# Layer 2's x^T by quadrant moves and 32x32 block transposes instead of TensorE transposes, in a two-layer graph attention kernel

## The chip, the cores and the metric

The kernel runs on one core of a Trainium2 chip. The metric is the device time of one execution in microseconds (us). TensorE is called PE in the profile, VectorE DVE, ScalarE ACT, GpSimd POOL and SyncE SP.

## What is computed

x is 2048 x 256, adj is a 2048 x 2048 matrix of zeros and ones, W_stack holds two 256 x 512 matrices. All are float32.

```python
def _gat_layer(x, W, adj):
    proj = x @ W
    Wh, Ws = jnp.split(proj, 2, axis=-1)
    scores = Wh @ Ws.T
    a = jax.nn.softmax(scores, axis=-1) * adj
    out = a @ Wh
    out = out + x
    return jax.nn.leaky_relu(out, NEG_SLOPE)
...
for l in range(2): x = _gat_layer(x, W_stack[l], adj)
x = _layernorm(x0 + x, axis=-1)
```

## The kernel before

The 2048 rows are 16 tiles of 128 (T = 16), and the columns of a score row are 4 banks of 512 (C = 4). The scores are computed as x (Wa Wb^T) x^T: `queries` makes y from the product matrix m and x^T ("keys"), and `score(l, s)` multiplies y of tile s with all keys. Each float32 operand is split into a high and a low part (`_hi`, `_lo`); scores take three products of the parts.

Layers are numbered l = 0 and 1 in the code; the text calls them layer 1 and layer 2. A layer runs in steps s = 0 to 15, one tile each, and tile s passes through the engines like this:

- PE: `score(l, s)`, four banks (L942 to L944), then `weigh(l, s-2)`: 16 high matmuls (L976) and 16 low ones (L988) of the transposed probabilities of tile s-2 with Wh.
- DVE, step s: `transpose_probs(s-2)` (four stream transposes of 128x512, L640), `maximum` of the four score banks (L601) with `add_values` and `leaky_relu` of tile s-3 between them (L655, L667), `negate_max` (L606), then `mask(s)`: four multiplications of the exponentials with adj (L623).
- ACT: the exponentials of the four banks (L456), the high parts of the transposed probabilities (`round_probsT`, L437), and one quarter of the quadrant moves (L471).
- POOL: the low parts (L292, L284) and the addition of x (L297).
- SP issues the DMAs. For each tile `move_quadrants(l, s)` issues 12 DMAs within SBUF (L219): after bank c of `mask(s)`, the 32-row quadrants a = 0, 1, 2 of that bank are copied from `probs` to `moved`. ACT issues the fourth. Together with the 32x32 block transposes of DVE this is the transposition of the probabilities. Then SP loads the 1 MB of adj for tile s+2 (L208), and in layer 2 it stores the output of tile s-4 (L225).

A mask of tile s writes `probs` again, so bank c of it waits for the moves of bank c of tile s-1. Score bank c of tile s+1 waits for bank c of `mask(s)`, because the exponentials lie in the score banks.

Each engine has its own order, written out by hand, and waits on semaphores. On SP it is, for a tile of layer 1's loop:

```python
with sp.Fori(2, T // 2 - 1) as u:
    for b in range(2):
        move_quadrants(l, 2 * u + b, b)
        load_adj(2 * u + b + 2, b)
```

x of layer 2 is written tile by tile by `leaky_relu` of layer 1 in DVE's step s = t + 3 (`x_all[:, 1, t, :]`, semaphore `x_next_ready`). For layer 2 its transpose is needed as keys. `transpose_x(l+1, u)` on PE transposes tiles 2u and 2u+1 (four 128x128 transposes with the identity, L884) into a bank of PSUM (`tp`), `keys_round` on ACT (L393) writes the high part and `keys_rest` on DVE (L581) the low part. Pairs 0 to 7 are transposed in the tail of layer 1 on PE: `score(15)`, pairs 0 and 1, `weigh(13)`, pairs 2 and 3, `weigh(14)`, pairs 4 and 5, `queries` 0 and 1 (L920 to L922), `weigh(15)`, pair 6, and further on pair 7.

Of the kernel before, what the change touches and what calls it, by code (L numbers as in the profile page):

```python
# [5 lines left out]
F32 = mybir.dt.float32  # L6
# [12 lines left out]
def gat_resnorm_kernel(nc: bass.Bass, x: bass.AP, adj: bass.AP, W: bass.AP, out: bass.AP):  # L19
# [9 lines left out]

    N, D = x.shape  # L30
# [7 lines left out]
    X_PARTS = [(0, 4), (4, 8), (8, T)]  # L38
    WARM_UP, STAY_WARM = 6, 3
# [5 lines left out]
    w_dram = W.rearrange("l (k p) c -> l p k c", p=P)  # L45
    w1_dram = W[1].rearrange("(n r) (j q c) -> q r j n c", r=BLK, q=A, c=BLK)

    with ExitStack() as ctx:
# [64 lines left out]
        xT_ready = sem("xT_ready")  # L113
        keys_hi_ready = sem("keys_hi_ready")
# [48 lines left out]

        m_halves = [scores[:, 0:2, 0:D], tp[:, 0, :].rearrange("p (k i) -> p k i", k=K)]

        def y_bank(n, f):
            return scores[:, 2 * (n % 2) + f, :]

# [29 lines left out]
        def _(sp):  # L198
# [23 lines left out]

            def store_out(t, b):
                sp.wait_ge(normed_ready, t + 1)
                sp.dma_start(out_dram[t], normed[:, b, :]).then_inc(out_stored[b], 16)  # L225
# [14 lines left out]
            for l in range(L):  # L240
# [4 lines left out]
                with sp.Fori(2, T // 2 - 1) as u:  # L245
                    for b in range(2):
                        move_quadrants(l, 2 * u + b, b)
                        load_adj(2 * u + b + 2, b)
                        if last:
                            store_out(2 * u + b - 4, b)  # L250
                for s in range(T - 2, T):
# [4 lines left out]
                    else:  # L256
                        load_adj(s + 2 - T, s % 2)
# [120 lines left out]
        def _(act):  # L378
            def wT_round(l, h):
# [5 lines left out]
                nc.scalar.copy(hi, by_k(wT_raw(l, h))).then_inc(wT_hi_ready, 1)  # L385
# [5 lines left out]
            def keys_round(l, u):  # L391
                act.wait_ge(xT_ready, l * U + u + 1)
                nc.scalar.copy(keys_hi[:, :, pair_cols(u)], by_k(tp[:, u % 2, :])).then_inc(keys_hi_ready, 1)  # L393
# [119 lines left out]
            for l in range(L):  # L513
# [25 lines left out]
                else:  # L539
# [8 lines left out]
                    for u in range(2, 6):  # L548
                        keys_round(l + 1, u)
                    step(l, T + 1, 1, split_next=False, scoring=False)  # L550
                    store_y(l + 1, 0)
                    store_y(l + 1, 1)
                    scale_pv_lo(l, T - 1, 1)
                    keys_round(l + 1, 6)
# [8 lines left out]
        def _(dve):  # L563
# [4 lines left out]
            def wT_rest(l, h):  # L568
                dve.wait_ge(wT_hi_ready, 2 * l + h + 1)
                hi, lo = wT(l, h)  # L570
                nc.vector.tensor_tensor(lo, by_k(wT_raw(l, h)), hi.bitcast(F32),
                                        ALU.subtract).then_inc(wT_split, 1)

# [5 lines left out]
            def keys_rest(l, u):  # L579
                dve.wait_ge(keys_hi_ready, l * U + u + 1)  # L580
                nc.vector.tensor_tensor(keys_lo[:, :, pair_cols(u)], by_k(tp[:, u % 2, :]),  # L581
                                        keys_hi[:, :, pair_cols(u)].bitcast(F32),
                                        ALU.subtract).then_inc(keys_split, 1)
# [121 lines left out]
            def step(l, s, b, values=True, finishing=True, scoring=True):  # L705
# [52 lines left out]
            for l in range(L):  # L758
# [10 lines left out]
                step(l, 3, 1)  # L769
                if last:  # L770
                    step(l, 4, 0)
                    step(l, 5, 1)
                with dve.Fori(3 if last else 2, T // 2 - 1) as u:
                    for b in range(2):
                        step(l, 2 * u + b, b)
                step(l, T - 2, 0)
# [19 lines left out]
                else:  # L796
# [15 lines left out]
                    for u in range(2, 6):  # L812
# [15 lines left out]
        def _(pe):  # L828
# [42 lines left out]
            def transpose_x(l, u):  # L871
# [6 lines left out]
                if l * U + u >= 2:  # L878
                    pe.wait_ge(keys_split, l * U + u - 1)
                if l > 0 and u == 0:  # L880
# [208 lines left out]
```

## Time and profile before

| what | value |
|---|---|
| time, median of 3 runs | 425.54 us (424.98 to 426.27) |
| time of the profiled execution | 425.95 us |
| its span in the profile | 423.9 us |
| PE busy | 416.0 us (98%) |
| DVE busy | 332.9 us (79%) |
| POOL busy | 236.1 us (56%) |
| ACT busy | 213.5 us (50%) |
| chain that ended last | PE 89%, DVE 4%, issue 2%, POOL 2% |

Busy time leaves out the issuing of DMAs, so SP has no share there; its issues are seen in a timeline. The chain is the work that ended last, followed back step by step. The profiled execution's time is 2.0 us above its span.

### The profile page before, as it was taken

The numbers are of one execution on the slowest core, as the hardware profiler recorded it, in microseconds if no ns is written. First come the engines' busy times: TensorE is split into PE (matmuls) and PEld (weight loads), VectorE is DVE, ScalarE is ACT, GpSimd is POOL, SyncE is SP. The second block draws the span as 40 slices with busy tenths as digits, with TensorE's granted clock in tenths as the row PEclk, the third lists the DMA queues.
The fourth block names the chain that finished last, engine by engine and source line by source line (L and its number), as shares of the span: only waits on it lengthen the run. The fifth ranks groups of instructions, "written<-read, shape, count | busy, mean of one in ns | idle before, by whom it ended". The sixth has DMA issues, their size and how long they took to land.

```text
span 423.9 us, 8232 instructions
## 1 busy us (share of the span) xinstructions
PE 416.0 (98%) x2217; PEld 360.0 (85%) x2217; DVE 332.9 (79%) x629; ACT 213.5 (50%) x507; POOL 236.1 (56%) x273
## 2 busy tenths in 40 slices
PE   8999999999999999999999999999999999999994
PEld 7988888888888888888989888888888888888894
DVE  3645989887888888888655589998898989899865
ACT  3533646555454545456443355564646555555560
POOL 2110257756565656665550016786868777777672
PEclk9999999999999999999999999999999999999998
DMA  7902767676666666665420067776766666666401
GB/s 249 244 28 55 207 202 209 200 199 192 198 191 198 188 197 188 192 194 171 113 87 0 24 199 225 202 209 197 218 207 205 196 209 189 211 182 215 141 12 37
DMA packets 37814, 71.86 MB, mean 170 GB/s; under 512 B 12960, under 2 KB 17824, under 8 KB 33696
## 3 DMA queue, kind: packets, MB, share of 16 engines
q1 hardware_dynamic: 31840, 63.47, 50.1%
q10 hardware_dynamic: 5952, 8.13, 7.4%
q8 instruction: 10, 0.16, 0.2%
q14 instruction: 12, 0.10, 0.1%
HBM read 36.96 MB, written 2.10 MB: 92 GB/s over the span
## 4 chain that ended last, share of the span: by engine, by line
PE 89%; DVE 4%; issue 2%; POOL 2%; ACT 1%; ACTq 1%; POOLq 0%; DVEq 0%
PE pv L976 26%; PE pv L988 13%; PE scores L942 13%; PE scores L943 13%; PE scores L944 13%; PE scores L922 2%; PE scores L920 2%; PE scores L921 2%; PE tp L884 2%; DVE bank_max L601 1%; POOL probsT_lo L292 1%; DVE probs L623 1%; PE pv L902 1%; PE tp L992 1%; ACT scores L456 1%
## 5 line engine op out<-in xcount | busy, mean ns | idle before, releaser
L292 POOL TENSOR_TENSOR probsT_lo<-probsT,probsT_hi 128x512 fp32r<-128x512 f32 x124 | 160.6, 1321 | 7.2 <-PE pv L988 4.1
L456 ACT ACTIVATE scores<-scores,neg_max 128x512 f32<-128x512 f32 x128 | 84.4, 659 | 98.5 <-DVE neg_max L606 98.5
L976 PE MATMUL pv<-wh,probsT_hi 128*128 128x512 f32 x496 | 117.8, 390 | 0.0
L976 PEld LDWEIGHTS pv<-wh,probsT_hi 128*128 128x128 f32 x496 | 92.9, 188 | 19.2
L623 DVE TENSOR_TENSOR probs<-scores,adj_sb 128x512 f32<-128x512 f32 x128 | 82.5, 685 | 25.7 <-ACT scores L456 25.7
L284 POOL TENSOR_TENSOR yT_lo<-yT,yT_hi 128x256 fp32r<-128x256 f32 x32 | 24.1, 753 | 140.2 <-ACT yT_hi L418 140.2
L942 PE MATMUL scores<-keys_hi,yT_hi 128*128 128x512 f32 x256 | 100.2, 391 | 0.6 <-DVE probs L623 0.6
L943 PE MATMUL scores<-keys_lo,yT_hi 128*128 128x512 f32 x256 | 100.0, 390 | 0.0
L944 PE MATMUL scores<-keys_hi,yT_lo 128*128 128x512 f32 x256 | 99.6, 389 | 0.0
L601 DVE TENSOR_REDUCE bank_max<-scores 128x1 f32<-128x512 f32 x128 | 86.6, 686 | 15.7 <-PE scores L944 14.3
L640 DVE STREAM_TRANSPOSE probsT<-moved 128x512 f32<-128x512 f32 x124 | 77.0, 678 | 0.1
L437 ACT CAST probsT_hi<-probsT 128x512 fp32r<-128x512 f32 x124 | 68.0, 618 | 2.5 <-DVE probsT L640 2.5
L988 PEld LDWEIGHTS pv<-wh,probsT_lo 128*128 128x128 f32 x512 | 65.6, 191 | 2.4
L988 PE MATMUL pv<-wh,probsT_lo 128*128 128x256 f32 x512 | 66.4, 283 | 0.0
L944 PEld LDWEIGHTS scores<-keys_hi,yT_lo 128*128 128x128 f32 x256 | 48.1, 188 | 10.3
L942 PEld LDWEIGHTS scores<-keys_hi,yT_hi 128*128 128x128 f32 x256 | 48.2, 188 | 10.0 <-issue 0.9
L943 PEld LDWEIGHTS scores<-keys_lo,yT_hi 128*128 128x128 f32 x256 | 48.2, 188 | 8.8
L418 ACT CAST yT_hi<-yT 128x256 fp32r (+1 forms) x32 | 13.0, 407 | 48.1 <-issue 29.1
L297 POOL TENSOR_TENSOR pv_lo<-pv_lo,x_all 128x256 f32<-128x256 f32 x31 | 23.0, 741 | 13.9 <-ACT pv_lo L426 13.8
L456 ACT ACTIVATION_READ_ACCUMULATOR scores<-scores,neg_max 128x1 f32 x128 | 26.1, 204 | 0.0
L426 ACT ACTIVATE pv_lo<-pv,inv_sum 128x256 f32<-128x256 f32 x31 | 14.6, 471 | 12.1 <-PE pv L988 9.8
L588 DVE TENSOR_TENSOR wh<-pv,wh 128x512 fp32r<-128x512 f32 x16 | 11.0, 687 | 12.2 <-ACT wh L398 12.2
(83 smaller groups left out, 364.6 us busy)
## 6 DMA issues: line engine op xcount, KB each, us to landing
adj_sb<-in_adj_dram SPq DMA_DIRECT2D x32, 1024.0 KB, 5.3
moved<-probs SPq DMA_DIRECT2D x372, 64.0 KB, 2.0
moved<-probs ACTq DMA_DIRECT2D x124, 64.0 KB, 2.8
out_dram<-normed SPq DMA_DIRECT2D x16, 128.0 KB, 4.9
x_all<-in_x_dram SPq DMA_DIRECT2D x2, 512.0 KB, 5.6
x_all<-in_x_dram SPq DMA_DIRECT2D x1, 1024.0 KB, 9.0
moved<-in_L_gnn_W_stack_dram SPq DMA_DIRECT2D x3, 256.0 KB, 3.5
moved<-in_L_gnn_W_stack_dram SPq DMA_DIRECT2D x4, 128.0 KB, 9.2
```

The costliest lines, as they stand in the source:

```text
L284: nc.gpsimd.tensor_tensor(yT_lo[:, b, :, :], yT[:, s, :, :], yT_hi[:, b, :, :].bitcast(F32), ALU.subtract).then_inc(yT_split, 1)
L292: nc.gpsimd.tensor_tensor(probsT_lo[:, j, :], probsT[:, j, :], probsT_hi[:, j, :].bitcast(F32), ALU.subtract).then_inc(probsT_split, 1)
L437: nc.scalar.copy(probsT_hi[:, j, :], probsT[:, j, :]).then_inc(probsT_hi_ready, 1)
L456: nc.scalar.activation(scores[:, c, :], scores[:, c, :], ACT.Exp, bias=neg_max[:, b:b + 1], accum_out=bank_sum[:, b, c:c + 1]).then_inc(ex ...
L601: nc.vector.tensor_reduce(bank_max[:, b, c:c + 1], scores[:, c, :], AX_X, ALU.max).then_inc(bank_max_ready, 1)
L623: nc.vector.tensor_tensor(kept, exps, allowed, ALU.mult).then_inc(masked, 1)
L640: nc.vector.transpose(probsT[:, j, :].rearrange("p (i a q) -> p a i q", i=JB, a=A), moved[:, b, :, (j // 2) * D:(j // 2 + 1) * D].rearrang ...
L942: nc.tensor.matmul(dst, yT_hi[:, b, k, :], hi, start=(k == 0), stop=False)
L943: nc.tensor.matmul(dst, yT_hi[:, b, k, :], lo, start=False, stop=False)
L944: mm = nc.tensor.matmul(dst, yT_lo[:, b, k, :], hi, start=False, stop=(k == K - 1))
L976: mm = nc.tensor.matmul(pv[:, b, :], hi, wh[:, m, :], start=m == 0, stop=False)
L988: mm = nc.tensor.matmul(pv[:, b, 0:D], lo, wh[:, m, 0:D], start=False, stop=m == T - 1)
```

## The change

The transposition of layer 2's x for tiles 0 to 11 (pairs 0 to 5) leaves PE. Instead:

- SP copies the pair's x in 32-row quadrants to `x_quads` (the space of `resid`, which layer 1 doesn't use): `move_x`, 16 DMAs for a pair, each of 32 partitions x 2 runs of 64 floats (256 bytes). Eight follow the adj load of SP's steps 4 to 13 (pairs 0 to 4, half a pair in each step); all 16 of pair 5 follow the moves of step 14.
- DVE transposes the pair in 32x32 blocks into `yT`, two stream transposes of 128x256: `transpose_x` on DVE, for pairs 0 to 4 between `negate_max` and `mask` of steps 6, 8, 10, 12 and 14, for pair 5 between the maxima of step 15. It waits ahead of them until all 16 DMAs of the pair have landed (`await_x_quads`).
- The high and low parts of these keys are then made from `yT` in SBUF instead of from `tp` in PSUM.
- PE transposes pairs 6 and 7 alone; pair 6 now stands ahead of `weigh(15)`.
- So that the blocks fit, the 256 channels of x are taken as (q k) instead of (k q): the two halves k are the even and the odd channels. The rows of W are loaded accordingly, and the remaining transposes on PE read x with a stride of two elements.
- DVE's loop over layer 1's steps is written out.

```diff
@@
-    w_dram = W.rearrange("l (k p) c -> l p k c", p=P)
+    w_dram = W.rearrange("l (p k) c -> l p k c", k=K)
+    HALVES = [(0, 1), (2, 3)]
+    BY_PE = [list(range(U)), list(range(U - 2, U))]
...
+        x_quads = resid[:, :, :].rearrange("p t c -> p (t c)")
...
+            def move_x(pair, halves):
+                sp.wait_ge(x_next_ready, 2 * pair + 2)
+                if not (isinstance(pair, int) and pair == 0):
+                    sp.wait_ge(x_blocks_ready, 2 * pair)
+                for q in halves:
+                    for a in range(A):
+                        sp.dma_start(x_quads.rearrange("p (t a c) -> p a t c", t=2, a=A)
+                                     [q * BLK:(q + 1) * BLK, a, :, :],
+                                     x_next_pairs[a * BLK:(a + 1) * BLK, pair, :, 2 * BLK * q:2 * BLK * (q + 1)]
+                                     ).then_inc(x_quads_moved, 16)
...
@@ SP
-                with sp.Fori(2, T // 2 - 1) as u:
+                if not last:
+                    for s in range(4, 6):
+                        move_quadrants(l, s, s % 2)
+                        load_adj(s + 2, s % 2)
+                        move_x(0, HALVES[s % 2])
+                with sp.Fori(2 if last else 3, T // 2 - 1) as u:
                     for b in range(2):
                         move_quadrants(l, 2 * u + b, b)
                         load_adj(2 * u + b + 2, b)
                         if last:
                             store_out(2 * u + b - 4, b)
+                        else:
+                            move_x(u - 2, HALVES[b])
                 for s in range(T - 2, T):
...
+                        if s == T - 2:
+                            move_x(U - 3, range(A))
                         load_adj(s + 2 - T, s % 2)
@@ DVE
+            def await_x_quads(pair):
+                dve.wait_ge(x_quads_moved, 16 * A * A * pair + 16 * A * A)
+            def transpose_x(quads, tiles, e):
+                nc.vector.transpose(
+                    tiles[:, :, e, :].rearrange("p t (a r) -> p t a r", a=A),
+                    quads.rearrange("p (t a r e) -> p e t a r", a=A, r=BLK, e=K)[:, e, :, :, :]
+                ).then_inc(x_blocks_ready, 1)
...
                     negate_max(l, s, b)
+                if pair is not None:
+                    await_x_quads(pair)
+                    for e in range(K):
+                        transpose_x(x_quads, yT_pairs[:, pair, :, :, :], e)
...
-                with dve.Fori(3 if last else 2, T // 2 - 1) as u:
...
+                    for t in range(6, T - 2):
+                        step(l, t, t % 2, pair=None if t % 2 else t // 2 - 3)
+                step(l, T - 2, 0, pair=None if last else U - 4)
...
                     maximum(l, T - 1, 1, 0)
                     leaky_relu(l, T - 4, 0)
+                    await_x_quads(U - 3)
+                    transpose_x(x_quads, yT_pairs[:, U - 3, :, :, :], 0)
                     for c in range(1, C):
                         maximum(l, T - 1, 1, c)
+                        if c == 1:
+                            transpose_x(x_quads, yT_pairs[:, U - 3, :, :, :], 1)
                     negate_max(l, T - 1, 1)
                     keys_rest(l + 1, 0)
                     keys_rest(l + 1, 1)
...
-                    for u in range(2, 6):
-                        keys_rest(l + 1, u)
+                    keys_rest(l + 1, 2)
+                    keys_rest(l + 1, 3)
                     step(l, T + 1, 1, scoring=False)
                     store_y(l + 1, 0)
+                    keys_rest(l + 1, 4)
+                    keys_rest(l + 1, 5)
@@ PE
                 score(l, T - 1, 1)
                 if l < L - 1:
-                    transpose_x(l + 1, 0)
-                    transpose_x(l + 1, 1)
                     weigh(l, T - 3, 1)
-                    transpose_x(l + 1, 2)
-                    transpose_x(l + 1, 3)
                     weigh(l, T - 2, 0)
-                    transpose_x(l + 1, 4)
-                    transpose_x(l + 1, 5)
                     queries(l + 1, 0)
                     queries(l + 1, 1)
+                    transpose_x(l + 1, 6)
                     weigh(l, T - 1, 1)
-                    transpose_x(l + 1, 6)
```

## Rows read from the trace of the kernel before

**Rows 1.** The page: span, and PE's busy time over the whole span.

```profile
span 423.9 us, 8232 instructions
PE 416.0 (98%) x2217; PEld 360.0 (85%) x2217; DVE 332.9 (79%) x629; ACT 213.5 (50%) x507; POOL 236.1 (56%) x273
```

**Rows 2.** One step: us, then PE, PEld, DVE, ACT, POOL busy, clock, DMA share, GB/s.

```profile
166.33:177.33 11.00, 11.00 (x57) 9.42 (x57) 9.50 (x18) 5.63 (x15) 6.61 (x6) 1.00 0.62 176
```

**Rows 3.** Timeline of SP (start, length, issues): moves of tiles 13 and 14.

```profile
177.24 7.50 SPq L219 DMA_DIRECT2D moved<-probs  x12
184.94 0.43 SPq L208 DMA_DIRECT2D adj_sb<-in_adj_dram  x1
188.14 7.50 SPq L219 DMA_DIRECT2D moved<-probs  x12
195.68 1.20 SPq L208 DMA_DIRECT2D adj_sb<-in_adj_dram  x1
```

**Rows 4.** Timeline of PE: score and weigh of step 14, `weigh(15)`.

```profile
179.97 0.40 PE L942 MATMUL scores<-keys_hi,yT_hi 128*128 128x512 f32 x1
...
185.44 3.79 PE L976 MATMUL pv<-wh,probsT_hi 128*128 128x512 f32 x16
...
215.66 0.62 PE L976 MATMUL pv<-wh,probsT_hi 128*128 128x512 f32 x2
```

**Rows 5.** Timeline of DVE: ends of steps 14 and 15.

```profile
186.36 0.16 DVE L606 TENSOR_REDUCE neg_max<-bank_max 128x1 f32<-128x4 f32 x1
187.42 2.64 DVE L623 TENSOR_TENSOR probs<-scores,adj_sb 128x512 f32<-128x512 f32 x4 [0.90 <-ACT scores L456]
...
197.37 0.16 DVE L606 TENSOR_REDUCE neg_max<-bank_max 128x1 f32<-128x4 f32 x1
...
198.91 2.48 DVE L640 STREAM_TRANSPOSE probsT<-moved 128x512 f32<-128x512 f32 x4
```

**Rows 6.** SP's source lines: ns of one issue, min/median/max.

```profile
L219 SPq DMA_DIRECT2D moved<-probs x372: 507/590/1600, 37.3 to 398.7; - x186
...
L225 SPq DMA_DIRECT2D out_dram<-normed x16: 332/360/580, 290.7 to 421.7; - x16
...
L235 SPq DMA_DIRECT2D moved<-in_L_gnn_W_stack_dram x4: 676/1727/5942, 6.3 to 15.8; - x4
```

**Rows 7.** The page's DMA issues: KB each, median us to landing.

```profile
moved<-probs SPq DMA_DIRECT2D x372, 64.0 KB, 2.0
moved<-probs ACTq DMA_DIRECT2D x124, 64.0 KB, 2.8
...
moved<-in_L_gnn_W_stack_dram SPq DMA_DIRECT2D x4, 128.0 KB, 9.2
```

**Rows 8.** Timeline of SP in layer 2: an adj load and a store.

```profile
355.16 0.42 SPq L208 DMA_DIRECT2D adj_sb<-in_adj_dram  x1
355.85 0.36 SPq L225 DMA_DIRECT2D out_dram<-normed  x1
```

**Rows 9.** The page's groups: the block transposes (busy us, mean ns, idle before).

```profile
L640 DVE STREAM_TRANSPOSE probsT<-moved 128x512 f32<-128x512 f32 x124 | 77.0, 678 | 0.1
```

**Rows 10.** Timeline of ACT: exponentials of tile 15, first casts of tile 14.

```profile
198.04 0.68 ACT L456 ACTIVATE scores<-scores,neg_max 128x512 f32<-128x512 f32 x1
...
200.70 2.21 ACT L437 CAST probsT_hi<-probsT 128x512 fp32r<-128x512 f32 x4
```

**Rows 11.** The chain in order of time: PE's transposes of pairs 0 and 1.

```profile
196.61 0.87 PE tp L884 x8
```

**Rows 12.** Timeline of PE in layer 2: transposes read with a stride.

```profile
404.66 2.08 PE L953 MATMUL scores<-ident,probs 128*128 128x128 f32 x16
```

**Rows 13.** The 128x512 matmul in PE's first microseconds and later; the clock at the end.

```profile
L992 PE MATMUL tp<-wh x9: 493/628/793, 1.5 to 6.8; 128*128 128x512 f32 x9
...
L976 PE MATMUL pv<-wh,probsT_hi 128*128 128x512 f32 x496 | 117.8, 390 | 0.0
...
418.00:424.00 6.00, 0.09 (x1) 0.00 (x0) 2.67 (x7) 0.00 (x0) 1.29 (x3) 0.66 0.19 66
```

More of the change, by code:

```diff
@@ L162, in wT_raw, with by_mk, xT_count, x_blocks @@
             return pv[:, h, :] if l == 0 else moved[:, 1, 2 + h, :]
+        yT_pairs = yT[:, :, :, :].rearrange("p (u t) k i -> p u t k i", t=2)
+        x_next_pairs = x_all[:, L - 1, :, :].rearrange("p (u t) c -> p u t c", t=2)
+        def by_mk(l, raw):
+            return raw.rearrange("p (m k n) -> p m k n" if l == 0 else "p (m n k) -> p m k n", m=K, k=K)
         m_halves = [scores[:, 0:2, 0:D], tp[:, 0, :].rearrange("p (k i) -> p k i", k=K)]
+        def xT_count(l, u):
+            return sum(len(BY_PE[i]) for i in range(l)) + BY_PE[l].index(u) + 1
+        def x_blocks(l, u):
+            return 2 * (u + 1)
+        def xT_part(l, u):
+            if u in BY_PE[l]:
+                return by_k(tp[:, u % 2, :]).rearrange("p k (t i) -> p k t i", t=2)
+            return yT[:, 2 * u:2 * u + 2, :, :].rearrange("p t k i -> p k t i")
+        def keys_part(keys, u):
+            return keys[:, :, pair_cols(u)].rearrange("p k (t i) -> p k t i", t=2)
         def y_bank(n, f):
             return scores[:, 2 * (n % 2) + f, :]
+        x_quads = resid[:, :, :].rearrange("p t c -> p (t c)")
         def by_k(bank):
@@ L391, in keys_round @@
             def keys_round(l, u):
-                act.wait_ge(xT_ready, l * U + u + 1)
-                nc.scalar.copy(keys_hi[:, :, pair_cols(u)], by_k(tp[:, u % 2, :])).then_inc(keys_hi_ready, 1)
+                if u in BY_PE[l]:
+                    act.wait_ge(xT_ready, xT_count(l, u))
+                else:
+                    act.wait_ge(x_blocks_ready, x_blocks(l, u))
+                if l > 0 and u == 0:
+                    act.wait_ge(scores_ready, C * l * T)
+                nc.scalar.copy(keys_part(keys_hi, u), xT_part(l, u)).then_inc(keys_hi_ready, 1)
             def wh_round(l, v):
@@ L703, in last_tile, with step @@
                                         ALU.add).then_inc(resid_ready, 1)
-            def step(l, s, b, values=True, finishing=True, scoring=True):
+            def step(l, s, b, values=True, finishing=True, scoring=True, pair=None):
                 last = l == L - 1
@@ L769, in _ @@
                 step(l, 3, 1)
+                step(l, 4, 0)
+                step(l, 5, 1)
                 if last:
-                    step(l, 4, 0)
-                    step(l, 5, 1)
-                with dve.Fori(3 if last else 2, T // 2 - 1) as u:
-                    for b in range(2):
-                        step(l, 2 * u + b, b)
-                step(l, T - 2, 0)
+                    with dve.Fori(3, T // 2 - 1) as u:
+                        for b in range(2):
+                            step(l, 2 * u + b, b)
+                else:
+                    for t in range(6, T - 2):
+                        step(l, t, t % 2, pair=None if t % 2 else t // 2 - 3)
+                step(l, T - 2, 0, pair=None if last else U - 4)
                 if last:
@@ L877, in transpose_x @@
                     pe.wait_ge(x_next_ready, (l - 1) * T + 2 * u + 2)
-                if l * U + u >= 2:
+                if u - 2 in BY_PE[l] or u < 2 and l > 0:
                     pe.wait_ge(keys_split, l * U + u - 1)
-                if l > 0 and u == 0:
+                if l > 0 and u == BY_PE[l][0]:
                     pe.wait_ge(m_split, L)
```

24 lines of the change are left out of this document (14 added, 10 removed).

## The prediction, made before the changed kernel ran

> **What bounds the kernel now.** I read the page first. PE is busy for 416.0 of 423.9 us [rows 1], so a microsecond taken off PE is gained as long as nothing else takes its place. Then I cut a step of layer 1 out of the middle: it lasts 11.00 us and PE is busy in all of it, at the full granted clock, while DVE has 9.50 [rows 2]. PE's own timeline gives the parts: score 5.47 us (179.97 to 185.44), weigh the rest, 5.5 us [rows 4].
>
> The busy shares say nothing of SP, and SP gets most of the new instructions, so its timeline came next. SP starts the 12 moves of tile 13 at 177.24 and those of tile 14 at 188.14, one step apart; 12 issues take 7.50 us, 0.63 each, the adj load starts 7.70 after the first move, and SP then waits for the next mask [rows 3]. It is occupied for about 8.1 of 11.0 us. The moves of tile 14 start when its first masked bank is there: the mask begins at 187.42, a bank is about 0.69, and the issue is at 188.14 [rows 3, 5].
>
> Last, the room that the masks have. Tile 13's first masked bank is there at 177.2, and the score that it releases starts at 179.97 [rows 3, 4]: a mask can be 2.8 us late before PE stands still.
>
> **What the change takes off PE.** Eight transposes take 0.87 us [rows 11], so 24 of them (pairs 0 to 5) are 2.6 us, all on the path. The 40 that stay read with a stride. The nearest strided ones take at most 2.08 us for 16 [rows 12], 0.115 to 0.13 each against 0.109; I take +0.3 us for the 40 (bounds 0 and 0.8). The key casts (from SBUF instead of PSUM), the new layout of W's rows (as many runs of the same length) and DVE's written-out loop keep their numbers of elements and lie beside PE; I take them as nothing, with no cover needed.
>
> **What it adds on SP.** Eight issues in each of steps 4 to 13, sixteen in step 14: 96 in all. Call the spacing of these issues c and the time from issue to landing of one L. No row has this shape. From below, c is that of the stores, 0.36 + 0.04 between two = 0.40; from above, that of the shortest issue of W's moves, which are cut into far shorter runs, 0.68 + 0.04 = 0.72 (the median of those four is 1.73, with the queue backed up) [rows 6]. The nearest rows are the quadrant moves, also SBUF to SBUF on 32 partitions: 0.59 alone, 0.63 spaced [rows 3, 6]. I take c = 0.63. L is 2.0 for SP's moves, 2.8 for ACT's [rows 7]; I take 2.0.
>
> SP's step becomes 12 moves until the adj load, 7.70; from an adj load to the issue behind it 0.69 [rows 8]; then 8c = 5.04: 13.43 us against 11.00. Behind these issues stand, on SP's queue, the next tile's quadrant moves.
>
> **What it adds on DVE, and the loop it closes.** Pair 0's second half is issued behind the moves of tile 5, and DVE awaits it in step 6 ahead of `mask(6)`. Behind that wait stand the mask, the moves of tile 6 (they need its first bank), the transposes of probabilities, and PE's score of tile 7. So in each pair of steps the chain is no longer PE's, but: SP's even step 13.43; SP's odd step until the last x issue starts, 7.70 + 0.69 + 7c = 12.80; landing 2.0; two block transposes; a masked bank and its semaphore 0.72 [rows 3, 5]. The block transposes have half the elements of the 0.68 us ones [rows 9]; between 0.3 (by elements) and 0.68 (all fixed) I take 0.35 each, 0.70. Sum: 13.43 + 12.80 + 2.0 + 0.70 + 0.72 = 29.65 us for two steps that take 22.00 now. That is 7.65 more per pair, or, with c and L open, 15c + L - 3.8. SP enters step 4 without lag. PE's 2.8 us of room are used up at the first pair; this sum and the tail below count from first move to first move, so they need no term of their own. Five pairs (0 to 4): 38.3 us.
>
> The odd step's own mask isn't what holds SP: with the score started at once, 5.5 us, maximum, negation, exponential and bank some 2.6 more, it is there after about 8, at a slow clock 11, of 13.43 us.
>
> **The tail of layer 1.** Count from the first move of tile 14 (188.14 now). Moves 7.54, a wait 0.1, 15c = 9.45, landing 2.0: pair 5's x is there at 19.1. On DVE the block transposes, three maxima and the negation follow: 0.35 + 0.6 + 0.35 + 0.6 + 0.69 + 0.16 = 2.75, neg_max at 21.85. `weigh(14)` hangs on it: tile 14's casts on ACT stand behind the exponentials of tile 15. Now they are 3.8 us behind neg_max (197.53 to 200.70, and 0.6 for the first), of which 0.5 go because the key casts no longer stand ahead [rows 5, 10]; so PE resumes at 25.15. It has had nothing since 11.1, when `weigh(13)` ended.
>
> A wait that long also costs clock. The first 128x512 matmuls took 628 ns at the median against 390 later, from 1.5 to 6.8 us, and at the end, with PE standing, the granted clock averages 0.66 [rows 13]. That is the 1.2 GHz level. Priced by the first stretch, 5.5 us at half speed, a resumption loses 2.75 us. In the pairs this lies within PE's own idle 7.65 us; here it is on the path. The Trainium skill, page "TensorE: Matmul & The Clock Gate", Part 1, says the same in general: the throttled state is the default and activity releases it. By a reading in which the clock never fell, the sum would be 2.75 lower.
>
> From 25.15: `weigh(14)` 5.55 + 2.75, `queries` 0 and 1 of 24 matmuls at 0.228 (5.47), pair 6 0.44, and `weigh(15)` starts at 39.4. Now it starts at 215.66 - 188.14 = 27.5 [rows 4]; of the 11.9 us, 0.44 are given back behind it. Tail: +11.4, which holds the 2.6 us saved already. With c and L open: 15c + L - 0.1. Moves and transposes of tile 15 fit in between (first mask at 26.6, casts some 10.5 later, 37).
>
> **The sum** is 38.3 + 11.4 + 0.3 = 50.0 us, or 90c + 6L - 18.8. On the profiled execution's own time, 425.95, that gives 475.9; its median lies 0.4 lower, so 475.5. Bounds: c = 0.40, L = 2.0 gives +29.2, 454.7; c = 0.72, L = 2.8 gives +62.8, 488.
>
> One rule speaks for less. The Trainium skill, page "DMA: Bandwidth & Descriptors", section "Issuing engines are not separate DMA queues", calls the time that a sequencer takes to initiate a DMA usually small beside the DMA. By that, c near 0, the change would cost nothing on SP. The trace doesn't agree here: an issue is 0.59 us, its landing 2.0, and twelve in a row are 7.50 us.
>
> **The rivals.**
> - Cheap issues: the short copies cost what the stores cost, c = 0.40. For it: a store of a whole tile, four times the partitions, is issued in 0.36. Against: it goes to DRAM, and the only copies within SBUF take 0.59. Time 455.
> - Dear short runs: 256 bytes a run are slow to land, as W's moves are with 9.2 us [rows 7] at c = 0.72. Then 64.8 + 55.2 - 18.8 = +101, 527. Against: those had 1024 runs a DMA, these 64. The page "DMA: Bandwidth & Descriptors" of the Trainium skill, Specifications, puts the size for full rate at 512 bytes; that stands beside this rival.
> - The clock stays down: with waits in every pair, PE keeps the low level, and its 22 us for two steps become some 44. Then PE is the bound again, at 5 x 22 more and the tail: about 550. Against: in the first stretch the clock rose by 6.8 us under continuous work, and PE has 22 us of it in each pair.
> - The other side, not slower: SP's issues are hidden. It decides at 15c + L = 3.8, which with L = 2.0 is c = 0.12. Then only pair 5's wait stays, some 2 us beside the 2.6 saved: 425. Against: no issue in the trace is under 0.33.
>
> **How the numbers follow.** Chances: forecast 0.76, cheap issues 0.11, dear runs 0.06, clock down 0.04, hidden 0.03. The forecast's time is the prediction, 475.5. The range runs from the cheap issues' 454 to the upper bound, 489, and leaves out the other three and a little of the forecast's tail. 0.3% is about what a measurement of this kernel can tell from no change; slower by more than that 0.96, within 0.02, faster 0.02.
>
> **What would show it.** In the profile after: SP's timeline without gaps in steps 4 to 13, x issues 0.63 apart, even steps 13.4 and odd ones about 16.2 between first moves; DVE waiting some 8 us ahead of its block transposes in steps 6 to 14, the DMA as releaser; PE idle about 7.6 us per pair and 14 us ahead of `weigh(14)`; a clock under 1.0 in layer 1; layer 2's steps unchanged at 11. The prediction is wrong if the spacing c is far from 0.63, if landing grows behind the adj load, or if SP has gaps.

## The result and the profile after

The changed kernel takes 488.14 us, the median of four runs (486.92 to 488.89), against 425.5 before: a ratio of 1.1466, with a 95% interval of 1.1446 to 1.1486. It is 62.6 us slower; the prediction was +50.0, and the time lies just inside the upper end of its range, 489. The profiled execution took 488.05 us with a span of 486.3, close to the median.

The page of the changed kernel, the parts that answer to [rows 1, 7, 9], with the granted clock in 40 slices and the shares of the chain that ended last:

```profile
span 486.3 us, 8213 instructions
...
PE 427.9 (88%) x2193; PEld 367.3 (76%) x2193; DVE 335.7 (69%) x641; ACT 214.0 (44%) x507; POOL 236.6 (49%) x273
...
PEclk9999999986979979899595999999999999999999
...
PE 46%; SPq 29%; DVE 10%; issue 6%; ACT 3%; DMA 2%; POOL 2%; ACTq 1%; DVEq 0%; POOLq 0%
...
L640 DVE STREAM_TRANSPOSE yT<-resid 128x256 f32<-128x256 f32 x12 | 4.7, 425 | 66.9 <-DMA resid<-x_all 66.9
...
resid<-x_all SPq DMA_DIRECT2D x96, 16.0 KB, 2.7
```

PE is busy for 88% of the span instead of 98%, and although it has 24 transposes less, its busy time has grown by 11.9 us: part of layer 1 runs at the lower clock, as PE's timeline below shows. SP's queue holds 29% of the chain that ended last. DVE stood before its new block transposes for 66.9 us, six times, one for each pair; the work itself is 4.7 us. The 11-us rhythm is gone in layer 1. One pair of steps in full, from the first move of tile 8 to that of tile 10 (columns as in [rows 2], where one step was 11.00 with PE busy in all of it):

```profile
142.71:174.43 31.72, 24.51 (x113) 20.53 (x113) 18.09 (x37) 11.27 (x28) 13.29 (x12) 0.88 0.48 141
```

SP's timeline over the same pair and over the tail, to be read against [rows 3]:

```profile
142.71 7.75 SPq L251 DMA_DIRECT2D moved<-probs  x12
150.66 0.42 SPq L240 DMA_DIRECT2D adj_sb<-in_adj_dram  x1
151.38 5.89 SPq L262 DMA_DIRECT2D resid<-x_all  x8
157.47 7.54 SPq L251 DMA_DIRECT2D moved<-probs  x12
165.21 0.42 SPq L240 DMA_DIRECT2D adj_sb<-in_adj_dram  x1
165.83 5.90 SPq L262 DMA_DIRECT2D resid<-x_all  x8
174.43 7.75 SPq L251 DMA_DIRECT2D moved<-probs  x12
...
237.87 8.21 SPq L251 DMA_DIRECT2D moved<-probs  x12
246.18 10.46 SPq L262 DMA_DIRECT2D resid<-x_all  x16
```

The even step runs from 142.71 to 157.47 with hardly a gap on SP: 14.76 us of issuing. The odd one, 16.96 us, has its gap at the end: the last x issue ends at 171.73, and the moves of tile 10 begin at 174.43. In that gap stand the landing, the block transposes and the first masked bank, as DVE's timeline shows (in brackets the idle time and what ended it):

```profile
141.24 0.77 DVE L640 STREAM_TRANSPOSE yT<-resid 128x256 f32<-128x256 f32 x2 [10.00 <-DMA resid<-x_all]
...
172.97 0.77 DVE L640 STREAM_TRANSPOSE yT<-resid 128x256 f32<-128x256 f32 x2 [10.43 <-DMA resid<-x_all]
...
257.87 0.45 DVE L640 STREAM_TRANSPOSE yT<-resid 128x256 f32<-128x256 f32 x1 [14.29 <-DMA resid<-x_all]
...
260.45 0.16 DVE L676 TENSOR_REDUCE neg_max<-bank_max 128x1 f32<-128x4 f32 x1
```

PE's timeline: the gaps ahead of the scores, the score of tile 15 and the tail, to be read against [rows 4]:

```profile
142.65 0.79 PE L1025 MATMUL scores<-keys_hi,yT_hi 128*128 128x512 f32 x1 [6.79 <-DVE probs L693]
...
174.37 0.80 PE L1025 MATMUL scores<-keys_hi,yT_hi 128*128 128x512 f32 x1 [7.21 <-DVE probs L693]
...
237.99 0.76 PE L1025 MATMUL scores<-keys_hi,yT_hi 128*128 128x512 f32 x1 [8.32 <-DVE probs L693]
238.55 0.63 PE L1026 MATMUL scores<-keys_lo,yT_hi 128*128 128x512 f32 x1
...
243.63 0.39 PE L1027 MATMUL scores<-keys_hi,yT_lo 128*128 128x512 f32 x1
...
245.90 3.79 PE L1059 MATMUL pv<-wh,probsT_hi 128*128 128x512 f32 x16
...
264.07 5.23 PE L1059 MATMUL pv<-wh,probsT_hi 128*128 128x512 f32 x16 [12.48 <-ACT probsT_hi L496]
269.14 2.20 PE L1071 MATMUL pv<-wh,probsT_lo 128*128 128x256 f32 x16
...
277.06 3.92 PE L1059 MATMUL pv<-wh,probsT_hi 128*128 128x512 f32 x16
```

A gap of 6.6 to 8.3 us ahead of a score costs a second time: the matmuls behind it take 0.63 us instead of 0.39 at first, and score 15 lasts 7.91 us (237.99 to 245.90) instead of 5.47 [rows 4]. The five scores behind a gap last between 6.9 and 8.3 us, so each loses 1.4 to 2.9. In the pair shown the gap of 7.2 and the 2.3 that its slow score loses are 9.5 of the 9.7 us by which it is longer than 22.

**Where the 62.4 us of the span came.** The first moves of tiles 4, 6, 8, 10, 12 and 14 start at 79.54, 110.88, 142.71, 174.43, 206.12 and 237.87. Before, tile 4's started at 78.28, tile 14's at 188.14 [rows 3]. Tile 4's moves, first after, then before:

```profile
79.54 8.77 SPq L251 DMA_DIRECT2D moved<-probs  x12
```

```profile
78.28 8.60 SPq L219 DMA_DIRECT2D moved<-probs  x12
```

So 1.26 us come ahead of step 4; the five pairs take 158.33 us instead of 109.86, +48.5; from tile 14's first move to `weigh(15)` it is 39.2 instead of 27.5, +11.7; and from there to the end 209.24 instead of 208.24, +1.0. The sum is 62.4.

### The profile page after: what moved, and what is told of

It is laid out like the page before. It is cut to its first block, busy times and chain, and to the rows that moved or that the text cites. A ratio compares the mean times of both kernels' runs of the same rounds, so it can differ in the third digit from the quotient of the medians.

```text
span 486.3 us, 8213 instructions
## 1 busy us (share of the span) xinstructions
PE 427.9 (88%) x2193; PEld 367.3 (76%) x2193; DVE 335.7 (69%) x641; ACT 214.0 (44%) x507; POOL 236.6 (49%) x273
## 4 chain that ended last, share of the span: by engine, by line
PE 46%; SPq 29%; DVE 10%; issue 6%; ACT 3%; DMA 2%; POOL 2%; ACTq 1%; DVEq 0%; POOLq 0%
SPq L251 16%; PE pv L1059 12%; SPq L262 12%; PE scores L1025 6%; PE pv L1071 6%; PE scores L1026 6%; PE scores L1027 6%; DVE bank_max L671 3%; DVE probs L693 2%; ACT scores L515 2%; DMA resid<-x_all 2%; DVE probsT L710 2%; PE scores L1005 2%; PE scores L1003 2%; PE scores L1004 2%
## 5 line engine op out<-in xcount | busy, mean ns | idle before, releaser
L1025 PE MATMUL scores<-keys_hi,yT_hi 128*128 128x512 f32 x256 | 105.4, 412 | 38.2 <-DVE probs L693 38.2
L1059 PE MATMUL pv<-wh,probsT_hi 128*128 128x512 f32 x496 | 119.2, 393 | 12.5 <-ACT probsT_hi L496 12.5
L1059 PEld LDWEIGHTS pv<-wh,probsT_hi 128*128 128x128 f32 x496 | 93.9, 190 | 32.2 <-issue 12.7
L1026 PE MATMUL scores<-keys_lo,yT_hi 128*128 128x512 f32 x256 | 104.1, 406 | 0.0
L1027 PE MATMUL scores<-keys_hi,yT_lo 128*128 128x512 f32 x256 | 103.3, 403 | 0.0
L1025 PEld LDWEIGHTS scores<-keys_hi,yT_hi 128*128 128x128 f32 x256 | 50.9, 199 | 49.6 <-DVE probs L693 29.1
L1027 PEld LDWEIGHTS scores<-keys_hi,yT_lo 128*128 128x128 f32 x256 | 50.6, 198 | 11.3
L1026 PEld LDWEIGHTS scores<-keys_lo,yT_hi 128*128 128x128 f32 x256 | 50.8, 198 | 9.6
L640 DVE STREAM_TRANSPOSE yT<-resid 128x256 f32<-128x256 f32 x12 | 4.7, 425 | 66.9 <-DMA resid<-x_all 66.9
```

The lines of the kernel that those rows point to most:

```text
L1025: nc.tensor.matmul(dst, yT_hi[:, b, k, :], hi, start=(k == 0), stop=False)
L1026: nc.tensor.matmul(dst, yT_hi[:, b, k, :], lo, start=False, stop=False)
L1027: mm = nc.tensor.matmul(dst, yT_lo[:, b, k, :], hi, start=False, stop=(k == K - 1))
L1059: mm = nc.tensor.matmul(pv[:, b, :], hi, wh[:, m, :], start=m == 0, stop=False)
```

## The experiments

Every run was timed against the kernel before, whose median in these comparisons was 425.4 to 425.5 us. The diffs are against the changed kernel unless another is named. The text calls the experiments runs 1 to 10 by their numbers here.

**1. The layout alone (e1_layout_only).** The new order of W's channels stays, all transposes go back to PE, nothing is moved.

```diff
-    BY_PE = [list(range(U)), list(range(U - 2, U))]
+    BY_PE = [list(range(U)), list(range(U))]
...
-                            move_x(u - 2, HALVES[b])
...
-                        if s == T - 2:
-                            move_x(U - 3, range(A))
```

> Only the channel order (even and odd channels as the two halves, W's rows loaded accordingly) is kept; all transposes of x stay on TensorE in the order of before, no x moves. If the order has a price of its own, it is what the changed kernel shows outside the steps with moves: 1.1 us more before tile 0 of layer 1 is weighed and some 0.9 us more behind the last weigh of layer 1: about 427.5 us. If the strided reads cost no more than the 0.3 us of the prediction: 425.8.

Measured 426.35 us, 1.002 (1.0011 to 1.0029): +0.85 us (interval 0.5 to 1.2), between the two expectations. That is what the strided reads and the new row order cost; everything else of the 62.6 comes with the moves of x and the work that goes with them.

**2. Half as many issues, the same bytes (e2_half_the_issues).** Each DMA moves 64 partitions instead of 32, four in a step instead of eight. The blocks land in other places, so the keys of tiles 0 to 11 hold other values.

```diff
+                        if q % 2:
+                            continue
+                        rows = slice(a // 2 * 2 * BLK, (a // 2 + 1) * 2 * BLK)
...
-                                     [q * BLK:(q + 1) * BLK, a, :, :],
-                                     x_next_pairs[a * BLK:(a + 1) * BLK, pair, :, 2 * BLK * q:2 * BLK * (q + 1)]
+                                     [q * BLK:(q + 2) * BLK, a, :, :],
+                                     x_next_pairs[rows, pair, :, 2 * BLK * q:2 * BLK * (q + 1)]
```

> The x moves of a pair are 8 DMAs of 64 partitions instead of 16 of 32: the same bytes in the same 256-byte runs, half the issues (blocks land in other places, so the keys of tiles 0 to 11 are wrong values). If SP's issue time closes the loop (0.74 us per issue in the loop, 0.65 in written-out code), a pair needs 31.7 - 8 x 0.74 = 25.8 us, pair 0 and the tail 5.2 less each: 488.1 - 23.7 - 5.2 - 5.2 = 454. If the short runs or the bytes were the price: 488, unchanged.

Measured 461.3 us, 1.0832 (1.0803 to 1.086): 26.8 us less than the changed kernel with the same bytes, so most of the price hangs on the number of issues. But 454 was expected. Two timelines of this run, of an odd step, show the rest. SP's:

```profile
153.15 0.42 SPq L240 DMA_DIRECT2D adj_sb<-in_adj_dram  x1
153.78 2.81 SPq L265 DMA_DIRECT2D resid<-x_all  x4
```

And DVE's:

```profile
159.70 0.77 DVE L643 STREAM_TRANSPOSE yT<-resid 128x256 f32<-128x256 f32 x2 [6.75 <-DMA resid<-x_all]
```

The last x issue starts at about 156.0 (four issues in 2.81 us), and DVE goes on only at 159.70, 3.7 us later; in the changed kernel this interval is 1.8. The x DMAs stand behind the 1 MB load of adj in SP's queue, and 6.55 us pass from the issue of that load to the last x. In the changed kernel, with eight issues in between, 7.8 us pass over the same stretch (165.21 to 172.97), more than these 6.55, so a floor set by the load wouldn't show there. That the load is what holds x back is tested in run 3.

**3. x ahead of adj (e7_half_x_first).** Run 2 with the four x issues moved in front of the adj load, to test just this.

```diff
                         move_quadrants(l, 2 * u + b, b)
+                        if not last:
+                            move_x(u - 2, HALVES[b])
                         load_adj(2 * u + b + 2, b)
...
-                        else:
-                            move_x(u - 2, HALVES[b])
```

> The kernel with half the issues (8 of 64 partitions a pair, blocks in other places), now with the x moves ahead of the adj load in each step instead of behind it. There the x of a pair landed 3.7 us behind its last issue and 6.6 us behind the issue of the 1 MB adj load, and the pair took 27.4 us instead of 25.8. If the moves queue behind that load, they land about 2 us after their issue now, a pair takes 25.2 us and the kernel 450. If landing has nothing to do with the load: 461 less at most 3 for the shorter way to the last issue.

Measured 450.56 us, 1.0582 (1.0554 to 1.061): 10.7 us less than run 2 by the order of two things on one queue. SP's timeline of this run:

```profile
141.32 7.55 SPq L251 DMA_DIRECT2D moved<-probs  x12
149.07 2.79 SPq L265 DMA_DIRECT2D resid<-x_all  x4
152.07 0.43 SPq L240 DMA_DIRECT2D adj_sb<-in_adj_dram  x1
```

And DVE's:

```profile
153.24 0.77 DVE L643 STREAM_TRANSPOSE yT<-resid 128x256 f32<-128x256 f32 x2 [4.37 <-DMA resid<-x_all]
```

From the last issue (151.25) to DVE it is 2.0 us now, and the adj load is issued inside the time in which x lands.

**4. SP's loop written out (e3_unrolled_sp).** Steps 6 to 13 of SP without a loop, so that the addresses are constants.

```diff
-                with sp.Fori(2 if last else 3, T // 2 - 1) as u:
...
+                    for s in range(6, T - 2):
+                        move_quadrants(l, s, s % 2)
+                        load_adj(s + 2, s % 2)
+                        move_x(s // 2 - 2, HALVES[s % 2])
```

> The changed kernel with SP's loop over layer 1's steps written out; nothing else. If what made the issues dearer than predicted (0.74 instead of 0.63 us) is the register arithmetic of the loop ahead of each, they fall to 0.65 as in pair 0, a pair to 29.5 us, and the time to 488.1 - 4 x 2.2 = 479. If the spacing is that of the DMAs behind it: 488.

Measured 480.54 us, 1.1294 (1.1266 to 1.1322): 7.6 us less. SP's timeline:

```profile
148.26 5.12 SPq L262 DMA_DIRECT2D resid<-x_all  x8
...
161.75 5.52 SPq L262 DMA_DIRECT2D resid<-x_all  x8
```

Eight issues take 5.12 us at best and 5.61 at worst here, where the loop needed 5.89. With 0.6 for the last, that is a spacing of 0.65 at best (0.66 on average over the steps that were in the loop) against 0.755. In the loop a register operation stands between every two, as the changed kernel's source line over two steps shows:

```profile
L262 SPq DMA_DIRECT2D resid<-x_all x17: 607/607/676, 139.4 to 171.1; - x17
L262 SPq FUSED_REGOPS  x16: 46/46/60, 151.3 to 171.0; - x16
```

The four pairs in the steps concerned take 120.2 us together (first moves of tiles 6 and 14 at 109.49 and 229.64) instead of 127.0, which is 6.8 of the 7.6 us. One pair is 30.0 us long, 0.4 from the 29.65 of the prediction.

**5. Pair 5 left to PE (e4_pair5_by_pe).** The 16 issues of step 14 and the wait in the tail go.

```diff
-    BY_PE = [list(range(U)), list(range(U - 2, U))]
+    BY_PE = [list(range(U)), list(range(U - 3, U))]
...
-                        if s == T - 2:
-                            move_x(U - 3, range(A))
```

> Pair 5 (tiles 10 and 11) is transposed by TensorE again; SP has no x moves in step 14 and VectorE no wait in step 15. If the sixteen moves of step 14 are what holds weigh(14), the last weigh of layer 1 starts some 25.5 us behind the first move of tile 14 instead of 39.2, and the time is 488.1 - 13.7 = 474. If the tail was late by other work (the clock, ScalarE's order): 486 to 488.

Measured 473.73 us, 1.1133 (1.1116 to 1.115): 14.4 us less, where 13.7 less was expected. `weigh(15)` follows 26.5 us behind tile 14's first move (236.47 to 263.00), with the changed kernel 39.2.

**6. The queue without the wait (e5_late_wait).** x goes into two buffers in turn, `resid` and `normed`, with a semaphore each, and DVE transposes a pair a whole step later. SP is written out, pair 5 is PE's. All 80 issues stay.

```diff
-        x_quads = resid[:, :, :].rearrange("p t c -> p (t c)")
+        x_quads_of = [a[:, :, :].rearrange("p t c -> p (t c)") for a in (resid, normed)]
...
-                        step(l, t, t % 2, pair=None if t % 2 else t // 2 - 3)
+                        step(l, t, t % 2, pair=t // 2 - 3 if t % 2 else None)
```

> Pairs 0 to 4 by SP as in the changed kernel, all 16 issues of each, but in two buffers that alternate, and VectorE awaits a pair one tile later (steps 7, 9, 11, 13 and, for pair 4, behind the negation of step 15). Pair 5 by TensorE, SP's loop written out. If there are two costs, SP's overfull queue and the wait that closes the loop, the wait's goes and the queue's stays: ten steps of 13.45 us instead of 11.0, 24 us, so about 448 to 450. If the wait is all that hurts, the queue catches up by itself: 427. If only the number of DMAs in flight counts: as with pair 5 by TensorE and the loop written out, some 465.

Measured 454.69 us, 1.0677 (1.0654 to 1.07). Runs 4 and 5 taken together would give 466.1 (488.1 - 7.6 - 14.4), if the two savings add up; no run has just these two. By this estimate, taking the wait out of the loop is worth another 11.4 us. The wait for x is gone from the list of waits, and 29 us of the queue alone stay. What DVE waits for longest now, in the view of waits (total, times, longest):

```profile
DVE probs L694 <- DMA moved<-probs: 28.9, 26, 1.6
```

It waits for the quadrant moves, which SP can't issue sooner, since its issues follow each other without a gap:

```profile
142.46 0.58 SPq L240 DMA_DIRECT2D adj_sb<-in_adj_dram  x1
143.14 5.12 SPq L262 DMA_DIRECT2D resid<-x_all  x8
148.36 7.53 SPq L251 DMA_DIRECT2D moved<-probs  x12
```

The rival that the wait alone made the kernel slow is out. It was 5 us more than expected: SP's steps were 14.0 us on average (tile 4's first move at 79.18, tile 14's at 219.15), not 13.4.

**7. Five issues for a pair (e6_five_issues).** One DMA stores a pair to DRAM in the even step, four load it back into quadrants in the odd one; DVE transposes a step later, SP is written out, pair 5 is PE's. x now passes the DMA engines twice.

```diff
-                for q in halves:
-                    for a in range(A):
...
+            def spill_x(pair):
+                sp.wait_ge(x_next_ready, 2 * pair + 2)
+                sp.dma_start(x_spill[pair].rearrange("r a t c -> a r t c"), x_next_pairs[:, pair, :, :]).then_inc(x_spilled, 16)
...
+                for q in range(A):
+                    sp.dma_start(x_quads[q * BLK:(q + 1) * BLK, :].rearrange("p (g c) -> p g c", c=2 * BLK),
+                                 x_spill[pair].rearrange("r a t (q c) -> q r (a t) c", q=A)[q]
+                                 ).then_inc(x_quads_moved, 16)
```

> The same five pairs in 5 issues each instead of 16: one store of the pair to DRAM in the order of the quadrants (even step), four loads of a quarter each (odd step), VectorE's wait in the steps of the late wait. SP then needs 8.9 and 11.0 us for its two steps. If SP's issue time is the cost, nothing is left of it, and five pairs' transposes are saved on TensorE: 425.5 + 0.9 for the channel order - 2.2 = 424.2. If it is the extra DMA work (bytes, short runs, now to DRAM and back), it stays clearly above 430.

Measured 426.39 us, 1.0019 (1.0005 to 1.0033): 61.7 us less than the changed kernel with more bytes; 424.2 had been expected. SP's timeline in this run:

```profile
132.90 7.68 SPq L254 DMA_DIRECT2D moved<-probs  x12
140.62 0.58 SPq L243 DMA_DIRECT2D adj_sb<-in_adj_dram  x1
141.30 2.53 SPq L267 DMA_DIRECT2D resid<-x_spill  x4
143.93 7.82 SPq L254 DMA_DIRECT2D moved<-probs  x12
```

And a stretch of 90 us of layer 1, columns as in [rows 2]:

```profile
100.00:190.00 90.00, 90.00 (x463) 77.18 (x462) 77.80 (x148) 46.28 (x116) 53.00 (x48) 1.00 0.77 218
```

PE is busy in all 90 us at the full clock. The odd step's SP work is 11.03 us (132.90 to 143.93), just what a step has, and the even one's gap makes up for it. Yet it isn't faster than before: `weigh(15)` starts at 214.84, 0.8 us earlier than in [rows 4], and the second score of layer 2 at 240.59, 1.1 earlier, but the third starts at 250.70 (250.48 before), behind a gap of 1.34 us on PE (0.30 before). ACT's timeline shows where the 1.3 us went, first before, then here:

```profile
242.96 1.25 ACTq L471 DMA_DIRECT2D moved<-probs  x2
```

```profile
241.88 2.55 ACTq L535 DMA_DIRECT2D moved<-probs  x2
```

Two DMA issues on ACT take 2.55 us instead of 1.25, one of them 1.65 (and one on SP 1.9 at the same moment). The cast behind them starts at 244.47 (244.25 before), and DVE's work on it, the next maxima and the mask, and so the third score, follow from it.

**8. The same in the channel order of before (e8_plain_five_issues, e11_plain_0_to_4).** Against run 7: W as before, runs of 128 bytes instead of 256; e8 moves pair 5 as well, e11 doesn't.

```diff
-    w_dram = W.rearrange("l (p k) c -> l p k c", k=K)
+    w_dram = W.rearrange("l (k p) c -> l p k c", p=P)
...
-                    sp.dma_start(x_quads[q * BLK:(q + 1) * BLK, :].rearrange("p (g c) -> p g c", c=2 * BLK),
-                                 x_spill[pair].rearrange("r a t (q c) -> q r (a t) c", q=A)[q]
+                    sp.dma_start(x_quads[q * BLK:(q + 1) * BLK, :].rearrange("p (g c) -> p g c", c=BLK),
+                                 x_spill[pair].rearrange("r a t (k q c) -> q r (a t k) c", q=A, k=K)[q]
```

> Six pairs (0 to 5) in 5 issues each by way of DRAM, with the channel order of before (the runs are 128 bytes, twice as many), late waits; pair 5 is loaded in SP's step 15 and transposed by VectorE behind the first y. If the channel order's 0.9 us and the SP issues were all the cost there is, the 2.6 us of TensorE's transposes are left as a gain: 423.0. If the short runs load the DMA engines or the issues get longer, 425 to 430.

> Five issues per pair, pairs 0 to 4, pair 5 by TensorE, with the channel order of before (128-byte runs instead of 256). It differs from the kernel with six pairs in the plain order (429.8) by pair 5 alone, and from the one with five pairs (426.4) by the channel order. If pair 5's store and late loads cost those 4 us and the channel order 0.9: 425.5. If the twice as many runs are what hurts: 429 again.

Measured 429.83 us, 1.0091 (1.0074 to 1.0108), and 429.22, 1.0101 (1.008 to 1.0121). The two agree, so pair 5 isn't what costs. Between e11 and run 7 only the channel order and the length of the runs differ: +2.8 us. The landing of issues on e11's page (KB each, median us):

```profile
resid<-x_spill SPq DMA_DIRECT2D x20, 64.0 KB, 5.9
```

The same on the page of run 7:

```profile
resid<-x_spill SPq DMA_DIRECT2D x20, 64.0 KB, 4.7
```

The loads land 1.2 us later, and the quadrant moves behind them on SP's queue take longer to issue: in steps 6 to 13 twelve of them take 8.1 to 9.9 us, in run 7 7.6 to 8.5. From the first move of tile 4 to that of tile 14 it is 113.1 us (77.37 to 190.51) instead of 110.5 (78.24 to 188.75). PE's room hides this until `weigh(14)`, for which PE stands 2.2 us and which then starts at the lower clock, as PE's timelines show, of e11 and of run 7:

```profile
203.67 5.39 PE L1063 MATMUL pv<-wh,probsT_hi 128*128 128x512 f32 x16 [2.23 <-ACT probsT_hi L501]
```

```profile
201.78 3.82 PE L1063 MATMUL pv<-wh,probsT_hi 128*128 128x512 f32 x16
```

`weigh(15)` starts at 217.82 instead of 214.84, 3.0 us later, which is all of the difference. Why these issues take longer isn't shown.

**9. Does written-out code cost time (e9_before_dve_unrolled).** The changed kernel and run 7 issue some DMAs in 1 to 2 us at moments when the DMA queue that brings instructions is at work. The changed kernel writes DVE's loop of layer 1 out; here the kernel before does the same, and nothing else.

```diff
-                with dve.Fori(3 if last else 2, T // 2 - 1) as u:
-                    for b in range(2):
-                        step(l, 2 * u + b, b)
...
+                    for t in range(6, T - 2):
+                        step(l, t, t % 2)
```

> The kernel before with VectorE's loop over layer 1's steps written out, as the change does; nothing else. The kernels that have it show one or two issues of 1.0 to 1.9 us on SP and ScalarE at the start of layer 2, at the moment in which instructions are loaded, and PE's first score of tile 2 comes 1.2 us later than in the kernel before. If the longer code moves such a load to that place, this one is slower by up to 1.2 us: 426.7. If the code's length has nothing to do with it: 425.5.

Measured 425.23 us, 0.9997 (0.9989 to 1.0006). DVE's longer code by itself costs nothing in the kernel before. But in this run's trace the load of instructions at the start of layer 2 stays at 235.9 (236.4 in the kernel before), ahead of the quadrant moves, while in run 7 it comes at 241.8, in the middle of them. So the run doesn't test what a load in that place costs.

**10. Five issues, SP as a loop (e10_five_issues_sp_rolled).** Against run 7:

```diff
-                    for s in range(6, T - 2):
-                        move_quadrants(l, s, s % 2)
-                        load_adj(s + 2, s % 2)
-                        (fetch_x if s % 2 else spill_x)(s // 2 - 2)
+                    with sp.Fori(3, T // 2 - 1) as u:
+                        for b in range(2):
+                            move_quadrants(l, 2 * u + b, b)
+                            load_adj(2 * u + b + 2, b)
+                            (fetch_x if b else spill_x)(u - 2)
```

> The kernel with five issues per pair, with SP's loop rolled again (each of its copies then has register arithmetic ahead of it, some 0.1 us; SP has 9.2 and 11.5 us of work in its two steps). If SP still fits beside 11.0 us a step thanks to the even steps: 426.4 as written out. If the odd step's 0.5 us too much is lost each time: 428 to 429. If its shorter code moves the instruction load away from the start of layer 2: 425.2.

Measured 430.04 us, 1.0098 (1.0075 to 1.0122): +3.65 against run 7, and above the highest of the expectations, 429. The four loads take 2.97 us instead of 2.53, and SP's timeline has tile 14's first move at 193.10 where run 7 has it at 188.75. PE's room takes this up until the last weighs of layer 1, where PE's timeline has gaps (in run 7 only one, of 0.88 us):

```profile
204.39 3.88 PE L1064 MATMUL pv<-wh,probsT_hi 128*128 128x512 f32 x16 [1.73 <-ACT probsT_hi L502]
...
211.67 0.74 PE L1076 MATMUL pv<-wh,probsT_lo 128*128 128x256 f32 x4 [1.98 <-POOL probsT_lo L351]
```

No version that moves x beats the kernel before; the best is run 7, 0.2% slower.

## Why the prediction was right, and where it wasn't

**SP's queue and DVE's wait close a loop: right.** The chain over two steps shows itself step by step in SP's and DVE's timelines, and the runs take it apart: halving the issues takes 26.8 us off, the wait out of the loop some 11.4 (the estimate at run 6); and with five issues a pair, a later wait, SP written out and pair 5 on PE (run 7) practically all of it is gone. The rival "hidden" is out: 80 issues without the wait still cost 29 us.

**The spacing c: the step that failed.** The prediction took 0.63 from the quadrant moves of [rows 3]. The x issues have 0.755 in the loop, (5.89 - 0.61) / 7. They are in the same loop as the moves of [rows 3], but their source address depends on the pair and is worked out in registers; run 4 shows the difference, some 0.66 without them. In a pair of the loop 15 x 0.125 = 1.9 us, of the 2.1 by which it came out longer (31.75 against 29.65). The even step was 14.76 instead of 13.43, the odd one 16.96 instead of 16.2. Pair 0 is written out and came out 1.7 longer: 0.9 by the spacing, and the adj load of step 4 stands 8.8 us behind the step's first move, where 7.70 had been taken. The 12 moves of tile 4 take 8.77 us there; they took 8.60 before the change, a row that the prediction passed over. Together the five pairs are 10.2 of the 12.4 us that the sum lacked, and the spacing is some 8.4 of them. That runs, clock or landing had grown is not what happened: the interval from the last issue to DVE was 1.8 us, against 2.0 taken.

**The range: held by luck.** Its upper end was c = 0.72 with L = 2.8. The spacing in the loop, 0.755, lies outside these bounds, and the landing, 1.8, outside the other way (2.0 to 2.8). The time stayed under 489 because the second bound was too wide where the first was too narrow.

**The landing L: right for this kernel, by a margin that wasn't seen.** The prediction named growth behind the adj load as a danger. It is real, as runs 2 and 3 show (3.7 against 2.0 us). In the changed kernel the last x lands 7.8 us behind the load's issue, past the 6.55 of run 2, so it isn't seen. The page's median of 2.7 covers all 96 issues; for the last of a pair 1.8 is the one that counts.

**DVE's part: nearly right.** 0.77 us for two block transposes, 0.70 taken; 0.6 to 0.7 from there to SP's move, 0.72 taken. The wait was put at some 8 us and is 9.9 to 11.4, and 14.3 in the tail.

**The clock: right in kind, too large in the tail.** After the gaps 0.63 us a matmul is the 1.2 GHz level, 0.39 the upper one; a score loses 1.4 to 2.9 us (2.2 on average), and all of it lies within the pair that SP sets, as forecast. PE's gaps were put at 7.6 us a pair and are 6.6 to 8.3, but that is agreement by luck: the 7.65 were to hold the clock's 2.75 as well, while the pair grew by 9.7 and its gap and the clock's loss stand side by side in it. In the tail the loss was on the path: `weigh(14)` took 7.1 us, 1.6 more than 5.5, and 2.75 had been taken. PE's wait ahead of it was 12.5 us, not 14, as score 15 and `weigh(13)` came late. What the first matmuls of a kernel lose was a poor measure for this restart. The Trainium skill's "TensorE: Matmul & The Clock Gate", Part 1, calls the throttled state the default that activity releases; the rows agree. The rival in which the clock stays down is out: by 243.63 it is up again.

**The tail: right in sum, by errors that cancel.** x was there 20.0 us after tile 14's first move (19.1 forecast; 16 issues took 10.46 us, spacing 0.66, in written-out code), `neg_max` at +22.7 (21.85), `weigh(14)` at +26.2 (25.15); the milder clock loss gave 1.15 back, and `weigh(15)` came at +39.2 (39.4).

**The front and the end: missed.** 1.26 us ahead of step 4 and 1.0 behind `weigh(15)`, where the sum had +0.3 for strides and 0.44 given back. Run 1 puts 0.85 us on the layout as a whole, a little above the upper bound of 0.8 that the strides had. Much of it lies at the front: in the nine traces with the new channel order tile 4's first move starts between 78.2 and 79.5 us (median 78.9), in the four with the old one between 77.4 and 78.3 (median 77.9). So the layout of W's rows, which the prediction took as nothing, comes with some 0.9 us there; which of its steps takes them isn't shown. What makes up the 1.0 at the end isn't settled.

**The rule on issuing.** The rival of cheap issues is out, too: no spacing of the x issues came near 0.40. The rival of dear short runs is out, since 1.8 us isn't 9.2. The Trainium skill's "DMA: Bandwidth & Descriptors", section "Issuing engines are not separate DMA queues", calls the time to initiate a DMA usually small beside the DMA; here 12 issues of 0.6 us take 7.5 us and each lands in 2.0. Runs 2 and 7 show that in this kernel the issuing is the price.

## What to carry to other kernels

Before work is moved from an engine that is full to "idle" DMA queues, add up the issues on the queue that gets them, at the spacing that such an issue has in such a loop (addresses worked out in registers cost 0.1 us each here), and see what stands behind them on that queue. Where an engine waits for the last of them ahead of work which in turn releases the queue's next issues, the two form a chain whose length is the step, whatever the busy shares say. Five larger DMAs for a pair, a wait one step later, SP's loop written out and pair 5 left to PE took nearly all of the 62.6 us back together (run 7); small urgent DMAs ahead of a large load were worth 10.7 us by themselves (run 3). The 2.2 us that the 20 transposes of pairs 0 to 4 cost on PE (by [rows 11]) never showed as a gain.

## What the runs showed of the hardware that was not expected

- Small moves issued behind a 1 MB load on the same queue had landed 3.7 us after the last issue (page median of all 4.4), ahead of it 2.0 us after (page median 2.0). The order was worth 10.7 us.
- An issue whose addresses come from registers has 0.1 us more spacing than one with constants (0.755 against 0.66).
- By way of DRAM, loads in runs of 128 bytes landed in 5.9 us, in runs of 256 bytes in 4.7; the issues behind them on the queue took longer too, and the kernel took 2.8 us more.
- After gaps of 6.6 to 8.3 us PE began a score at the 1.2 GHz level each time, and the longer gaps weren't the ones that cost more: the gap of 6.6 us was followed by a loss of 2.9, that of 7.6 by one of 1.4, and the wait of 12.5 us in the tail by one of 1.6.
- DMA issues on ACT and SP took 1.0 to 2.4 us, up to four times the usual, at moments when instructions were being loaded. Behind the first 30 us this holds for all eight issues over 1 us in the trace of the kernel before, and for all seven in that of the changed kernel (1.5 us at 304.1, with a load at 304.3); in run 7 five of 13 stand beside no such load. This is a coincidence in time, and no run moves a load to test it. In run 7 one such issue on ACT (at 241.9, with a load at 241.8) accounts for 1.3 us. The rest of the way to the expected 424.2 is open.
